# Two graph layers on one core: four tiles in the last block, x's table in nine blocks, column copies from round 3, and another split of the second layer's columns

### What does this kernel compute?

```python
# x: 12500 x 96; src, dst: 200000 edges, sorted by dst; edge attributes: 200000 x 32 and 200000 x 17
def _L0_gnn_ref(x, edge_index, edge_attr, We, be, W1, b1, W2, b2, gamma, beta):
    src, dst = edge_index[0], edge_index[1]
    msg = jax.nn.relu(x[src] + edge_attr @ We + be)
    aggr = jax.ops.segment_sum(msg, dst, num_segments=x.shape[0])
    h = x + aggr
    h = jax.nn.relu(h @ W1 + b1) @ W2 + b2
    mean = jnp.mean(h, axis=0)
    var = jnp.mean(jnp.square(h - mean), axis=0)
    h = (h - mean) * jax.lax.rsqrt(var + BN_EPS) * gamma + beta
    return jax.nn.relu(h)

def _L1_gnn_ref(x, edge_index, edge_attr, W1, b1, W2, b2, Ws, bs, Wn, bn):
    src, dst = edge_index[0], edge_index[1]
    w = jax.nn.relu(edge_attr @ W1.T + b1) @ W2.T + b2
    agg = jax.ops.segment_sum(w * x[src], dst, num_segments=x.shape[0])
    return jax.nn.relu(x @ Ws.T + bs + agg @ Wn.T + bn)

x = _layernorm(x + _L0_gnn_ref(x, edge_index, edge_attr_32, ...), axis=-1)
x = _layernorm(x + _L1_gnn_ref(x, edge_index, edge_attr_17, ...), axis=-1)
```

### What was edited?

The last block of both layers holds 512 edges in its upper four tiles. Its lower four tiles are masked: their rows aren't gathered, and the sums over them aren't made; the features and messages of that half are still computed, from what the buffer holds. Its edge attributes and indices are loaded to match, the indices with one more DMA for each of src and dst, in pieces of four values. TensorE turns three groups of x's table behind each block instead of two. In the first layer the column copies and single rows begin with round 3 instead of round 5. In the second layer VectorE copies 144 columns a round instead of 160, and ScalarE 176 instead of 160.

```diff
+    LAST = BLOCK // 2
-    COL_FROM = (5, 1)
+    COL_FROM = (3, 1)
...
     DVE_SECOND = {0: ((0, 0, 24), (0, 24, 20)), 1: ((0, 44, 24), (0, 68, 20)),
-                  2: ((0, 88, 20), (0, 108, 20)), 3: ((2, 0, 16), (2, 16, 16))}
-    ACT_SECOND = {0: ((1, 64, 20), (2, 112, 16)), 1: ((1, 84, 24), (1, 108, 20)),
-                  2: ((2, 32, 20), (2, 52, 20)), 3: ((2, 72, 20), (2, 92, 20))}
+                  2: ((0, 88, 20), (0, 108, 20)), 3: ((2, 0, 16),)}
+    ACT_SECOND = {0: ((1, 64, 20), (2, 108, 20)), 1: ((1, 84, 24), (1, 108, 20)),
+                  2: ((2, 16, 24), (2, 40, 20)), 3: ((2, 60, 24), (2, 84, 24))}
+    XT_STEP = 3
...
-                sp.dma_start(tB[BLK_B - 1:BLK_B, :],
-                             a[E - BLOCK:E].rearrange("(b e) -> b e", e=BLOCK)).then_inc(idx_rows_in[2 * n + 1], 16)
+                for h in range(2):
+                    sp.dma_start(tB[BLK_B - 1:BLK_B, :].rearrange("b (p h j) -> b h p j", h=2, j=HALF)[:, h],
+                                 a[E - LAST:E].rearrange("(b p j) -> b p j", p=P, j=HALF)).then_inc(idx_rows_in[2 * n + 1], 16)
...
+            def gather(layer, table):
+                with pool.Fori(0, COL_FROM[layer]) as t:
+                    for u in range(RING):
+                        gather_block(layer, table, t, u, 0, TILES)
+                with pool.Fori(COL_FROM[layer], ROUNDS - 1) as t:
+                    for u in range(RING):
+                        gather_block(layer, table, t, u, 0, TILES - (u in SHORT))
+                for u in range(RING):
+                    gather_block(layer, table, ROUNDS - 1, u, HALF * (u == RING - 1), TILES - (u in SHORT))
...
-                pe.wait_ge(rows_in[u][h], gathered(0, t, h, u, short))
+                if not (isinstance(t, int) and t * RING + u == BLOCKS - 1 and h == 0):
+                    pe.wait_ge(rows_in[u][h], gathered(0, t, h, u, short))
...
-                    for j in range(TILES):
+                    low = HALF if isinstance(b, int) and b == BLOCKS - 1 else 0
+                    for j in range(low, TILES):
...
-                            for n in range(2 * (t * RING + u), min(2 * (t * RING + u + 1), XT_GROUPS)):
+                            for n in range(XT_STEP * (t * RING + u), min(XT_STEP * (t * RING + u + 1), XT_GROUPS)):
                                 turn_x(n)
```

More of the change, by code:

```diff
@@ L70, in gnn_two_layers_kernel @@
     META = 12
-    SHARED = (BLOCKS * BLOCK - E) // TILES
+    LAST = BLOCK // 2
+    SHARED = ((BLOCKS - 1) * BLOCK + LAST - E) // HALF
+    assert SHARED * HALF == (BLOCKS - 1) * BLOCK + LAST - E and 0 <= SHARED <= P
     ROW_U = RING // 2
@@ L89, in gnn_two_layers_kernel @@
     DVE_SECOND = {0: ((0, 0, 24), (0, 24, 20)), 1: ((0, 44, 24), (0, 68, 20)),
-                  2: ((0, 88, 20), (0, 108, 20)), 3: ((2, 0, 16), (2, 16, 16))}
-    ACT_SECOND = {0: ((1, 64, 20), (2, 112, 16)), 1: ((1, 84, 24), (1, 108, 20)),
-                  2: ((2, 32, 20), (2, 52, 20)), 3: ((2, 72, 20), (2, 92, 20))}
+                  2: ((0, 88, 20), (0, 108, 20)), 3: ((2, 0, 16),)}
+    ACT_SECOND = {0: ((1, 64, 20), (2, 108, 20)), 1: ((1, 84, 24), (1, 108, 20)),
+                  2: ((2, 16, 24), (2, 40, 20)), 3: ((2, 60, 24), (2, 84, 24))}
     XT_TILES = -(-N // P)
     XT_GROUPS = -(-XT_TILES // HALF)
-    XT_ROUNDS = -(-XT_GROUPS // (2 * RING))
+    XT_STEP = 3
+    XT_ROUNDS = -(-XT_GROUPS // (XT_STEP * RING))
+    assert XT_GROUPS <= XT_STEP * ((COL_FROM[0] - 1) * RING + COL_U)
     XT_LOAD = TILES
@@ L119, in gnn_two_layers_kernel @@
                edge_attr_17.rearrange("(r j) f -> r (j f)", j=TILES)]
-    EA_LAST = E // TILES - P
+    ea_last = [edge_attr_32.rearrange("(r j) f -> r (j f)", j=HALF)[E // HALF - P:E // HALF, :],
+               edge_attr_17.rearrange("(r j) f -> r (j f)", j=HALF)[E // HALF - P:E // HALF, :]]
     x1 = nc.dram_tensor("x1_rows", (N, D), f32).ap()
@@ L457, in gathered @@
             full, less = 16 * HALF, 16 * (HALF - 1)
-            before = layer * ROUNDS * full
+            before = layer * (ROUNDS - (u == RING - 1)) * full
             if layer and h == 1 and u in SHORT:
@@ L569, in edges, with load_edges @@
                 sp.reg_mov(loaded, 0)
-                def load_edges(start, u, s):
-                    sp.wait_ge(eaT_made, s + 1)
-                    sp.dma_start(ea[:, u, 0:TILES * F], ea_rows[layer][ds(start, P), :]).then_inc(ea_in[u], 16)
+                def load_edges(t, u):
+                    sp.wait_ge(eaT_made, t * RING + (u + layer * BLOCKS + 1))
+                    if isinstance(t, int) and t * RING + u == BLOCKS - 1:
+                        sp.dma_start(ea[:, u, HALF * F:TILES * F], ea_last[layer]).then_inc(ea_in[u], 16)
+                    else:
+                        sp.dma_start(ea[:, u, 0:TILES * F], ea_rows[layer][ds(t * (RING * P) + u * P, P), :]).then_inc(ea_in[u], 16)
                 def stored_so_far():
@@ L595, in one_round @@
                     for u in range(RING):
-                        last = isinstance(t, int) and t == ROUNDS - 1 and u == RING - 1
-                        load_edges(EA_LAST if last else t * (RING * P) + u * P, u, t * RING + (u + layer * BLOCKS))
+                        load_edges(t, u)
                         if not (isinstance(t, int) and t == 0):
@@ L604, in one_round @@
                                 release_if_stored()
-                        if layer == 0 and isinstance(t, int) and XT_SLOTS <= t * RING + u - 1 < XT_LOADS:
-                            load_x(t * RING + u - 1)
+                        if layer == 0 and isinstance(t, int) and XT_SLOTS <= t * RING + u < XT_LOADS:
+                            load_x(t * RING + u)
                     if layer == 0 and isinstance(t, int) and t == 0:
@@ L697, in _, with gather_block @@
             nc.gpsimd.memset(eps_c[:, :], EPS).then_inc(consts_set, 1)
-            def gather(layer, table, first, end, columns):
-                with pool.Fori(first, end) as t:
-                    for u in range(RING):
[L702 to L710, removed]
+            def gather_block(layer, table, t, u, first, end):
+                s = t * RING + (u + layer * BLOCKS)
+                pool.wait_ge(idx_ready, s + 1)
+                pool.wait_ge(agg_made, s + 1)
+                pool.sem_inc(pool_waited, 1)
+                for j in range(first, end):
+                    nc.gpsimd.indirect_dma_start(
+                        out=g[:, u, j * D:(j + 1) * D], out_offset=None, in_=table[:, :],
+                        in_offset=bass.IndirectOffsetOnAxis(ap=idx[:, u, j:j + 1].bitcast(u32), axis=0),
+                    ).then_inc(rows_in[u][j // HALF], 16)
+            def gather(layer, table):
+                with pool.Fori(0, COL_FROM[layer]) as t:
+                    for u in range(RING):
+                        gather_block(layer, table, t, u, 0, TILES)
[4 more added lines that the diff above has]
+                    gather_block(layer, table, ROUNDS - 1, u, HALF * (u == RING - 1), TILES - (u in SHORT))
             def normalize(c, u):
@@ L725, in _ @@
             pool.sem_inc(idx_ready, RING)
-            gather(0, x, 0, COL_FROM[0], False)
-            gather(0, x, COL_FROM[0], ROUNDS, True)
+            gather(0, x)
             each_chunk(pool, normalize)
@@ L731, in _ @@
                 pool.wait_ge(stored[n], STORES[n])
-            gather(1, x1, 0, COL_FROM[1], False)
-            gather(1, x1, COL_FROM[1], ROUNDS, True)
+            gather(1, x1)
         @block.tensor
@@ L860, in window @@
                         last = nc.tensor.matmul(ps_agg[0:D, 0:wide], g[:, u, j * D:(j + 1) * D], of[:, j, 0:wide],
-                                                start=(j == 0), stop=(j == TILES - 1))
+                                                start=(j == low), stop=(j == TILES - 1))
                     return last
@@ L1224, in take_columns @@
                             act.sem_inc(act_waited, 1)
-                        if tile == 2 and u == 2 and first == 32:
+                        if tile == 2 and u == 2 and first == 16:
                             act.wait_ge(eaT_made, third_turned(r - 1 if isinstance(r, int) else t))
@@ L1305, in _ @@
                 nb = BLK_B if n % 2 else BLK_A
-                dve.wait_ge(idx_rows_in[n], 48 if n % 2 else 16)
+                dve.wait_ge(idx_rows_in[n], 64 if n % 2 else 16)
                 nc.vector.tensor_copy(rowsf[0:nb, n, :], raw[n]).then_inc(rows_cast, 1)
@@ L1365, in _ @@
             nc.vector.tensor_copy(ps_iota, iota_row[:, :]).then_inc(tables_zeroed, 1)
-            nc.vector.memset(rel_v[0:SHARED, BLOCKS - 1, :], -1.0).then_inc(tables_zeroed, 1)
+            nc.vector.memset(rel_v[:, BLOCKS - 1, 0:HALF], -1.0).then_inc(tables_zeroed, 1)
+            nc.vector.memset(rel_v[0:SHARED, BLOCKS - 1, HALF:TILES], -1.0).then_inc(tables_zeroed, 1)
             dve.wait_ge(weights_in, 16 * WEIGHT_DMAS)
@@ L1382, in _ @@
```

(5 more changed lines are left out.)

### What does the profiler show before the change?

The page is one execution under the profiler, slowest core; times in us unless marked ns, Lnnn a source line. Parts: engine busy times, 40 slices in busy tenths (PEclk is TensorE's granted clock), DMA queues, the critical chain, the costliest instruction groups (busy, mean ns, idle before and its releaser), DMA issues.

```text
span 3677.4 us, 100342 instructions
## 1 busy us (share of the span) xinstructions
PE 2745.1 (75%) x14906; PEld 2113.2 (57%) x14907; DVE 2018.9 (55%) x17557; ACT 2059.9 (56%) x15342; POOL 2746.0 (75%) x2976
## 2 busy tenths in 40 slices
PE   6776666666666666666678888888788878878786
PEld 4444444444444444444467777776677767767675
DVE  3145555554555554555446666666666666666564
ACT  3145555555555555555456666666666666666663
POOL 7777777777777777777577777777777777777776
PEclk9889999898999999998758767868777877787777
DMA  5222222222222222222232222222222222222221
GB/s 130 54 54 54 55 55 54 55 56 55 55 54 55 56 54 55 54 55 55 68 94 55 52 52 52 56 53 52 52 56 52 52 55 53 53 52 56 51 57 43
DMA packets 191267, 209.23 MB, mean 57 GB/s; under 512 B 82188, under 2 KB 145060, under 8 KB 191212
## 3 DMA queue, kind: packets, MB, share of 16 engines
q0 software_dynamic: 91520, 140.76, 18.3%
q1 hardware_dynamic: 99692, 67.85, 6.6%
HBM read 198.67 MB, written 9.60 MB: 57 GB/s over the span
## 4 chain that ended last, share of the span: by engine, by line
POOL 57%; issue 23%; PE 8%; DVE 5%; ACT 2%; DVEq 2%; DMA 1%; SPq 1%; POOLq 1%; ACTq 1%
POOL g L707 56%; DVE xgT L479 3%; PE bank L860 2%; PE bank L847 2%; PE bank L836 1%; ACT xgT L479 1%; DVEq L475 1%; PE bank L810 1%; DMA g<-in_x_dram,idx 1%; DVE g L1468 1%; PE bank L802 1%; ACTq L475 0%; PE bank L893 0%; SPq L430 0%; PE bank L894 0%
## 5 line engine op out<-in xcount | busy, mean ns | idle before, releaser
L707 POOL DMA_INDIRECT g<-in_x_dram,idx x1436 | 1356.8, 945 | 438.7 <-issue 436.2
L707 POOL DMA_INDIRECT g<-x_rows,idx x1424 | 1344.2, 944 | 437.0 <-issue 421.7
L479 DVE COPY xgT<-spare 96x4 uint8 x15072 | 1197.6, 196 | 834.7 <-issue 833.0
L479 ACT COPY xgT<-spare 96x4 uint8 x13840 | 1384.9, 189 | 401.1 <-issue 392.3
L847 PE MATMUL bank<-V_s,hT 97*128 97x96 f32 x3136 | 556.9, 348 | 313.0 <-DVE g L1468 307.1
L860 PE MATMUL bank<-onehot,g 128*96 128x80 f32 (+1 forms) x6272 | 768.9, 291 | 4.8 <-DVE aggA L1447 4.8
L860 PEld LDWEIGHTS bank<-onehot,g 128*96 128x96 f32 x6272 | 749.0, 207 | 5.9 <-issue 5.6
L847 PEld LDWEIGHTS bank<-V_s,hT 97*128 97x128 f32 x3136 | 519.9, 256 | 369.5 <-DVE g L1468 231.1
L810 PE MATMUL bank<-g,ident 128*128 128x384 f32 (+1 forms) x784 | 374.0, 562 | 358.2 <-DMA g<-in_x_dram,idx 354.4
L1132 ACT ACTIVATE g<-bank 128x384 f32<-128x384 f32 x392 | 190.4, 486 | 613.0 <-PE bank L810 607.5
L1203 ACT ACTIVATE hT<-bank,cols 96x512 f32<-96x512 f32 x392 | 259.2, 680 | 375.3 <-PE bank L836 356.6
(11 more groups left out here) (115 smaller groups left out, 1372.8 us busy)
## 6 DMA issues: line engine op xcount, KB each, us to landing
gx<-in_x_dram SPq DMA_DIRECT2D x3344, 0.4 KB
gx<-x_rows SPq DMA_DIRECT2D x3072, 0.4 KB
ea<-in_edge_attr_dram SPq DMA_DIRECT2D x196, 128.0 KB
g<-in_x_dram,idx POOLq DMA_INDIRECT x1436
g<-x_rows,idx POOLq DMA_INDIRECT x1424
ea<-in_edge_attr_dram SPq DMA_DIRECT2D x196, 68.0 KB
shared<-in_x_dram SPq DMA_DIRECT2D x25, 187.5 KB
shared<-in_x_dram SPq DMA_DIRECT2D x12, 384.0 KB, 4.0
```

The costliest lines, as they stand in the source:

```text
L479: last = self.copy(xgT_bytes[:, to:to + 4], xT_bytes[:, ds(col, 4)])
L707: nc.gpsimd.indirect_dma_start(out=g[:, u, j * D:(j + 1) * D], out_offset=None, in_=table[:, :], in_offset=bass.IndirectOffsetOnAxis(ap=id ...
```

### How fast was the old version?

| quantity | before |
|---|---|
| median of three runs | 3679.57 us (3679.22 to 3681.03) |
| the profiled execution's own time | 3679.29 us |
| its span | 3677.4 us |
| TensorE matmul busy | 2745.1 us (75%) |
| VectorE busy | 2018.9 us (55%) |
| ScalarE busy | 2059.9 us (56%) |
| GpSimd busy | 2746.0 us (75%) |
| share of GpSimd and of "issue" in the chain that ended last | 57% and 23% |

### Did it help?

New time over old: 0.9963, so close to no change.

The changed kernel takes 3665.99 us, the median of seven runs (3663.86 to 3670.08), against 3679.57 us before in the same comparison (seven runs, 3677.69 to 3681.03). The ratio is 0.9963, with a 95% interval of 0.9954 to 0.9973. That is 13.6 us less; 13.4 us less was predicted.

What follows compares the result with a forecast made beforehand. GpSimd's gathers, 1.25 us each, were taken to bound both layers. Savings of 7.5 + 0.8 + 5.6 = 13.9 us, less 0.5 us for an unhidden delay at the start, gave 3666.2 us, range 3661.5 to 3672.

Steps and rivals of the forecast that it cites:

- moving 16 columns a round from VectorE to ScalarE would change nothing: Second layer's column copies: the moved columns weigh on engines with idle time, so no change in time was expected.
- Six gathers fewer: First layer, GpSimd's bounding stream: columns starting two rounds earlier remove six gathers, 6 x 1.25 = 7.5 us saved.
- Four gathers fewer at the end of the first layer: First layer's end: TensorE doesn't wait for the last gather, so only half of the last 1.65 us sum counts, 0.8 us.
- Four gathers fewer at the end of the second layer: Second layer's end: last sum starts 4.2 us earlier and half of its 2.84 us is saved, 1.4 us; 5.6 us together.
- The start costs nothing: First block: x's table's third group and extra index DMAs delay its sum; 3 us hidden, 0.5 us added for an unhidden part.
- a late ScalarE: Strongest way to no gain: 16 more columns delay gathers' buffers, 0.3 us in each of 48 rounds, 14.4 us, giving 3680.6 us.

### Why was the prediction right, and which step of it was not?

The predicted 3666.2 us was met (3665.99 us), and most of the time went where the sum said, with one step of the reasoning wrong: that moving 16 columns a round from VectorE to ScalarE would change nothing. The main cause of the gain is that GpSimd, whose indirect gathers follow one another at 1.25 us each and bound both layers, has fewer of them ahead of the points where another engine waits for the last one: six fewer in the first layer were worth 8.2 us, and four fewer at the end of the second 4.9 us.

- **Six gathers fewer, by columns from round 3 instead of round 5.** The prediction took 6 x 1.25 = 7.5 us. With the columns from round 5 again and all else as changed the kernel took 3674.89 us, 8.2 us more than the 3666.66 us of the changed kernel beside it. This is the larger part of the gain. The second layer's gathers took the same time in both (1772.3 and 1772.4 us), so the difference lies in the first layer.
- **Four gathers fewer at the end of the first layer count for little.** The prediction gave them 0.8 us together with half a sum, against 5.0 us if each counted. With the four gathered again the kernel took 3666.47 us, the same. GpSimd's last gather was issued 5.3 us later, and the layer's last sum ended 0.9 us later, within the 2 us by which two profiles of the changed kernel differ there: TensorE was still at the block ahead. No run shows the 0.8 us by themselves.
- **Four gathers fewer at the end of the second layer count.** The prediction gave 4.2 us for the earlier start of the last sum and 1.4 us for its half, 5.6 us together. The traces show 4.8 us from the layer's first gather to the end of the last sum (1783.5 us before, 1778.7 after). The start came only 3.5 us earlier, since the sum that now holds it began 0.5 us later after the layer's first gather and took 2.77 us instead of the 2.37 us of before, and the half sum took 1.49 instead of 2.84 us. With the gathers put back alone the kernel took 3671.55 us, 4.9 us more. This term was 0.8 us too large.
- **The start costs nothing.** The prediction added 0.5 us for larger steps of x's table and more index DMAs. The first block's sum ended at 44.04 instead of 43.55 us, and the gather that needs it started at 46.54 us as before. The 3 us of slack read from the trace were there, and nothing shows the 0.5 us.
- **The three undoings add up.** 8.2 - 0.2 + 4.9 = 12.9 us. The change as a whole was worth 13.6 us at first, and 12.2 us when the changed kernel was run again beside these. The sums over the masked halves were in none of the three undoings, so what they gave is not seen apart from this spread.
- **That the number was met to 0.2 us is luck.** The first profile of the changed kernel is 15.4 us shorter than that of the kernel before: the second layer starts 8.4 us earlier, its edges take 4.8 us less, and the work behind the last sum takes 2.2 us less, at a higher granted clock of TensorE (0.78 against 0.50), which the prediction didn't count. A second profile is 11.0 us shorter, with 6.1, 4.8 and nothing at the end.
- **The step that failed: "the moved columns should change nothing".** It was argued from idle time on both engines in the kernel before, and the change itself takes about 3 us a round of VectorE's idle time away, as told below. With 160 columns on each engine again and all else as changed the kernel took 3698.47 us, 31.8 us more than the changed kernel and 0.6% slower than the kernel before. The shift of 16 columns a round from VectorE to ScalarE is what keeps the 13 us from becoming a loss. The prediction's sum would have been the same without the shift, so that it came out is luck here too. The danger that the prediction named, a late ScalarE, didn't come; VectorE was the engine without room.

What took VectorE's room is idle time and none of its operations. In the changed kernel the instruction queue moves 263 packets instead of 35, about five more for each of the second layer's rounds ((263 - 35) / 47 = 4.9), and the head of each round stands still for about 4.5 us instead of 1 (62.5 us in 14 rounds, 14.7 us before). With the first layer's columns from round 5 again, where VectorE's program is longer by two unrolled rounds, there were 35 packets and 14.6 us of idle time: within the change it is the earlier start of the columns that brings the stall. And the kernel before took 3703.31 us, 24.1 us more, when 48 instructions that are never executed were put ahead of VectorE's second loop: 265 packets, 51.5 us of stalls in 13 rounds. So the place of that loop in the program costs VectorE about 3 us a round. (By the idle time before all its one-hots: 254.7 - 119.5 us over 47 rounds, 2.9 us, in the kernel before with the 48 instructions, and 273.0 - 119.5, 3.3 us, in the changed one.) Whether that costs the kernel time depends on the columns. Without the stall 160 are free: in the kernel before a gather of the second layer starts every 1777.1 / 1423 = 1.249 us. With the stall 144 are free: 1772.4 / 1419 = 1.249 us in the changed kernel. With both, the gathers fall behind: 1801.4 us instead of 1777.1 in the kernel before with the 48 instructions, and 1802.1 instead of 1772.4 in the changed kernel with 160 columns. That the stall makes up all of those 31.8 us is not shown, as no run has this kernel without it.

The packets come with the stall in all ten profiles: 35 packets and 1 us at the head of a round in two, 263 to 265 and about 4 us in eight. The Trainium skill has a rule that bears on it, on the page Runtime: NRT & Kernel Launch, section Instruction fetch mechanics: the sequencer holds a window of two blocks, and a taken branch to a target outside of it must fetch the block before it can go on. The trace agrees with it in kind, with packets and a stall once a round at the head of the loop; no run here shows the size of the window. What decides which places are free stays open: the slow kernel with 160 columns was moved by 98 and by 245 instructions and remained at 3696.56 and 3696.72 us, the second time nearly where the kernel before has its loop. That the fetches are VectorE's own is argued, as the packets don't name an engine: only VectorE's program was changed where the packets rose from 35 to 265, and in the changed kernel three of a round's five packets start in VectorE's idle time.

### What carries over to other kernels?

Count a removed instruction of the bounding stream in full only where nothing later is held by another engine: six gathers in mid-stream gave 8.2 us, four at a layer's end where TensorE was behind gave nothing that could be seen, and four at the very end gave 4.9. When a change alters the length of an unrolled part ahead of a long runtime loop, compare the instruction queue's packets of the two profiles first: 35 against 263, and the idle time before the one-hots (119.5 us against 273.0, put down to "issue"), told of a stall that cost 24.1 us where VectorE had no room for it. And don't read slack off an engine's busy share (VectorE was at 55%): undo a "free" rebalancing once before you call it free.

### What did the runs show of the hardware?

- A loop of one engine can pay for where it lies in its program: 48 instructions that are never executed, put ahead of the loop, cost 24.1 us, with 230 more instruction packets of about 8 KB (2.17 MB in 265) and about 4 us of idle time instead of 1 at the head of a round.
- The profile puts this idle time under "issue". It looks like an engine with nothing to wait for, and only its size (4.5 instead of 1 us) and the instruction queue (263 packets instead of 35) give it away.
- At the very end the same work took different times at different clocks of TensorE: after the last addition the two products and the transposes behind them took 1.07, 1.00 and 0.68 us in the first profile of the changed kernel, where the granted clock from 3652 to 3662 us was 0.78, and 1.98, 1.88 and 1.15 us in the second, where it was 0.50, the lower of the two levels, from 3654 to 3664 us. That is 2.75 against 5.01 us in sum. In the kernel before they took as long as in the second, also at 0.50.
